# Causal attention and FFN of a two-layer network on one core: earlier stack loads, plan rate 1.1, values read in place, mask folded into half of the maxima; last hidden tile shared

## The diff under test

- The stack loads of the next group are issued behind the rows of the group's item 0 (all four heads) where the group is group 0 or an odd one, and behind items 1 and 2 in group 2; they wait for the earlier group's last scores of the second pass, no longer for its last output bank. In group 1 that is one item earlier.
- `RATE` of the plan goes from 1.0 to 1.1.
- The values of a group are not copied into `values_group`; the matmul reads `values` in place.
- Diagonal banks that hold one head (8 of the 11 of an item) lose the matmul that adds the causal mask; VectorE reads them with a fused add of a wide mask and maximum, which writes the sum to a tile that nobody reads.
- FFN: the last hidden tile holds the 42 columns of the linear half at column 0 and those of the gate at column 64, so it takes one product in place of two; GELU and the product with the linear half work on 42 rows. `hidden` keeps its 128 rows, and GpSimd clears its last tile once per FFN. The loads of `w1` are split in two each.

```diff
@@ -59,6 +59,8 @@
 HID = 682
 NHT = -(-HID // P)
 HLAST = HID - (NHT - 1) * P
+FULL = (NHT - 1) * P
+GATE_AT = 64
 
 
 
@@ -70,7 +72,7 @@
 
 TURN_LAG = 2
 ROWS_LAG = 4
-RATE = 1.0
+RATE = 1.1
 
 
 def first_pass_slots():
@@ -108,6 +110,7 @@
 
 
 SLOTS, SLOTS_TO = first_pass_slots()
+MASKED = [m for m, (n, what) in enumerate(SLOTS) if len(what) == 4 and what[1] == 1 and what[3] == ITEMS[n][1]]
 LAST_SLOT = {n: m for m, (n, what) in enumerate(SLOTS) if len(what) == 4}
 
 
@@ -566,14 +569,14 @@
     identf, identb = k["identf"], k["identb"]
     S = Stage(nc, k["pool"], " ".join(f"stack{g}" for g in range(1, NG)) + " "
               + " ".join(f"rows{n}" for n in range(len(ITEMS)))
-              + " causal ones_rows scored bank_read max_out max_split scores_kq exped pv_done cleared o_out values_in recip w_in")
+              + " causal ones_rows scored bank_read max_out max_split scores_kq exped pv_done cleared mask_in o_out recip w_in")
     SCORE, PV, FIRST_PASS, NFP = 0, 4, 5, 3
     with ExitStack() as ctx:
         sb = scratch(k, ctx)
         stacks = [stacks, (sb("stack_q", [P, NCH, GH, CH], BF16), sb("stack_k", [P, NCH, GH, CH], BF16))]
         probs = sb("probs", [P, 2, GH, CH])
-        vcur = sb("values_group", [P, 2, NT, GH, VW])
         osb = sb("o_dims", [P, CH])
+        wide_mask, unread = sb("wide_mask", [P, CH]), sb("masked_scores", [P, 2, CH])
         chunk_max = sb("chunk_max", [P, 2, GH, TPC, NCH])
         neg_max = sb("neg_max", [P, 2, GH * TPC])
         mT = sb("max_rows_f", [GH * TPC, 2, P])
@@ -589,12 +592,15 @@
                     for i in range(PARTS):
                         sp.dma_start(stacks[g % 2][0][KS + i:KS + i + 1, c, :, :], mrow[:, n % 2, i, :])\
                             .then_inc(S[f"rows{n}"], 16)
-                    turn = n % NCH - (g > 0)
-                    if g + 1 < NG and 0 <= turn < 2:
+                    items = (0,) if g % 2 or not g else (1, 2)
+                    if g + 1 < NG and n % NCH in items:
                         if g:
-                            sp.wait_ge(S["bank_read"], SLOTS.index((NCH * g - 1, "outputs")) + 1)
-                        for j in range(GH // 2):
-                            load_stack(sp, parts, stacks[(g + 1) % 2], g + 1, turn * GH // 2 + j, S[f"stack{g + 1}"])
+                            earlier = [s for s, step in enumerate(STEPS) if step[1] == g - 1]
+                            sp.wait_ge(S["scores_kq"], 2 * (earlier[-1] + 1))
+                        share = GH // len(items)
+                        first = items.index(n % NCH) * share
+                        for j in range(first, first + share):
+                            load_stack(sp, parts, stacks[(g + 1) % 2], g + 1, j, S[f"stack{g + 1}"])
                 sp.wait_ge(S["w_in"], 16)
 
             @block.gpsimd
@@ -640,8 +646,8 @@
                     for j in range(heads):
                         out = bank[:, j * width:(j + 1) * width]
                         ins = pe.matmul(out, sq[0:KS, c, j0 + j, i * P:(i + 1) * P], sk[0:KS, cc, j0 + j, 0:width],
-                                        start=True, stop=not diag, skip_group_check=True)
-                        if diag:
+                                        start=True, stop=not (diag and heads > 1), skip_group_check=True)
+                        if diag and heads > 1:
                             ins = pe.matmul(out[:, width - P:width], identb[:, :], k["mask_qk"][:, :], start=False,
                                             stop=True, skip_group_check=True)
                     ins.then_inc(S["scored"], 1)
@@ -649,8 +655,6 @@
                 def pv(s):
 
                     n, g, c, kt = STEPS[s]
-                    if n % NCH == kt == 0:
-                        pe.wait_ge(S["values_in"], g + 1)
                     if kt == 0:
                         if n == 0:
                             pe.wait_ge(S["cleared"], 1)
@@ -660,7 +664,7 @@
                         pe.wait_ge(S["causal"], DIAGONAL.index(s) + 1)
                     off = max(0, kt - TPC * c) * P
                     for j in range(GH):
-                        ins = pe.matmul(ps[32 * j:32 * j + VW, PV, off:CH], vcur[:, g % 2, kt, j, :],
+                        ins = pe.matmul(ps[32 * j:32 * j + VW, PV, off:CH], values[:, kt, g * GH + j, :],
                                         probs[:, s % 2, j, off:CH], start=(kt == 0), stop=(s in ITEM_END),
                                         skip_group_check=True)
                     ins.then_inc(S["pv_done"], 1)
@@ -726,12 +730,9 @@
             def _(dve):
 
                 dve.memset(ps[:, PV, :], 0.0).then_inc(S["cleared"], 1)
-
-                def values_of(g):
-                    if g >= 2:
-                        dve.wait_ge(S["pv_done"], len(STEPS) // NG * (g - 1) + 2)
-                    dve.tensor_copy(vcur[:, g % 2, :, :, :], values[:, :, g * GH:(g + 1) * GH, :])\
-                        .then_inc(S["values_in"], 1)
+                dve.memset(wide_mask[:, 0:CH - P], 0.0).then_inc(S["mask_in"], 1)
+                dve.tensor_copy(wide_mask[:, CH - P:CH], k["mask_qk"][:, :]).then_inc(S["mask_in"], 1)
+                dve.wait_ge(S["mask_in"], 2)
 
                 def read_bank(m):
                     n, what = SLOTS[m]
@@ -748,9 +749,18 @@
                     if n >= 2:
                         dve.wait_ge(S["max_out"], n - 1)
                     width = (i + 1) * P if cc == c else CH
-                    dve.tensor_reduce(chunk_max[:, n % 2, j:j + heads, i, cc],
-                                      bank[:, 0:heads * width].rearrange("p (h n) -> p h n", h=heads), AX.X,
-                                      ALU.max).then_inc(S["bank_read"], 1)
+                    if m in MASKED:
+                        at = MASKED.index(m)
+                        if at >= 2:
+                            dve.wait_ge(S["bank_read"], MASKED[at - 2] + 1)
+                        dve.tensor_tensor_reduce(out=unread[:, at % 2, 0:width], in0=bank[:, 0:width],
+                                                 in1=wide_mask[:, CH - width:CH], scale=1.0, scalar=-3e38, op0=ALU.add,
+                                                 op1=ALU.max, accum_out=chunk_max[:, n % 2, j, i, cc:cc + 1])\
+                            .then_inc(S["bank_read"], 1)
+                    else:
+                        dve.tensor_reduce(chunk_max[:, n % 2, j:j + heads, i, cc],
+                                          bank[:, 0:heads * width].rearrange("p (h n) -> p h n", h=heads), AX.X,
+                                          ALU.max).then_inc(S["bank_read"], 1)
                     if m == LAST_SLOT[n]:
                         dve.wait_ge(S["bank_read"], m + 1)
                         dve.tensor_reduce(neg_max[:, n % 2, :], chunk_max[:, n % 2, :, :, 0:c + 1]
@@ -788,14 +798,11 @@
                                       v[:, :, :, 0:D], r.to_broadcast([P, TPC, GH, D]), ALU.mult)\
                         .then_inc(S["bank_read"], 1)
 
-                values_of(0)
                 for m in steps_slots(-1):
                     read_bank(m)
                 for s, (n, g, c, kt) in enumerate(STEPS):
                     for m in steps_slots(s):
                         read_bank(m)
-                    if (n % NCH, kt) == (1, 4) and g + 1 < NG:
-                        values_of(g + 1)
                 for m in steps_slots(len(STEPS)):
                     read_bank(m)
     S.end()
@@ -1073,14 +1080,14 @@
 def ffn_weights(k, ctx):
 
     sb = scratch(k, ctx)
-    return dict(w1=sb("w1", [P, KT, 2, NHT * P]), w2=sb("w2", [P, NHT, C]), b1=sb("b1", [P, 2, NHT]), lg=sb("lg", [P, KT]),
+    return dict(w1=sb("w1", [P, KT, 2 * FULL + P]), w2=sb("w2", [P, NHT, C]), b1=sb("b1", [P, 2, NHT]), lg=sb("lg", [P, KT]),
                 lb=sb("lb", [P, KT]), b2=sb("b2", [P, C]), hs=sb("hs_f", [P, TPC, C]))
 
 
 def zero_ffn_padding(k, pool, F):
 
     done = k["ahead"]["w_zero"]
-    pool.memset(F["w1"][:, :, :, HID:NHT * P], 0.0).then_inc(done, 1)
+    pool.memset(F["w1"][:, :, 2 * FULL:2 * FULL + P], 0.0).then_inc(done, 1)
     pool.memset(F["w2"][:, NHT - 1, :], 0.0).then_inc(done, 1)
     pool.memset(F["b1"][:, :, :], 0.0).then_inc(done, 1)
 
@@ -1093,14 +1100,16 @@
     eng.wait_ge(ahead["w_zero"], 3)
     for i in (1, 0):
         for t in range(KT):
-            eng.dma_start(F["w1"][:, t, i, 0:HID], a["L1_ffn_w1"][l, t * P:(t + 1) * P, i * HID:(i + 1) * HID])\
-                .then_inc(ahead["w1_in"], 16)
+            w = a["L1_ffn_w1"][l, t * P:(t + 1) * P, i * HID:(i + 1) * HID]
+            eng.dma_start(F["w1"][:, t, i * FULL:(i + 1) * FULL], w[:, 0:FULL]).then_inc(ahead["w1_in"], 16)
+            at = 2 * FULL + i * GATE_AT
+            eng.dma_start(F["w1"][:, t, at:at + HLAST], w[:, FULL:HID]).then_inc(ahead["w1_in"], 16)
     with nc.allow_non_contiguous_dma(reason="small vectors, one element to a partition"):
         for i in range(2):
             v = row(a["L1_ffn_b1"])
```

(28 more changed lines are left out.)

## What the kernel has to compute

```python
# x: (2, 2048, 256) f32; four sublayers, each x = layernorm(x + f(x))
def causal(q, k, v):                       # sublayers 1 and 3: 16 heads of 16, 2048 tokens
    s = einsum('bhqd,bhkd->bhqk', q, k)    # sublayer 3 projects through a latent and has rotary
    s = where(tril, s, -inf)
    return einsum('bhqk,bhkd->bqhd', softmax(s), v) @ Wo
# sublayer 2: a linear layer on inputs and weights rounded to MXFP4 blocks
# sublayer 4: DEPTH = 2 layers of windowed attention (8 heads of 64, window 128), then
def ffn(h):                                # h: token-shifted, layer-normed; HID = 682
    a, g = split(h @ w1 + b1, 2)           # w1: 256 x 1364
    return (a * gelu(g)) @ w2 + b2         # w2: 682 x 256
```

## Baseline

| | us |
|---|---|
| median of 3 runs | 4441.09 (4441.04 to 4442.19) |
| the profiled execution, its own time | 4444.75 |
| its span | 4443.1 |
| PE busy | 3852.1 (87%) |
| DVE busy | 2924.3 (66%) |
| ACT busy | 2046.0 (46%) |
| POOL busy | 894.0 (20%) |

### Its profile

One profiled execution on the slowest core, in us unless ns is written; L12 is line 12 of the kernel. 1 busy time (PEld: TensorE's weight loads), 2 busy tenths in 40 slices (PEclk: granted clock), 3 DMA queues, 4 the chain that ended last, 5 costly groups with the idle time before them and its releaser, 6 DMA issues. The chain is left out here.

```text
span 4443.1 us, 60919 instructions
## 1 busy us (share of the span) xinstructions
PE 3852.1 (87%) x20308; PEld 1852.5 (42%) x20308; DVE 2924.3 (66%) x6609; ACT 2046.0 (46%) x3685; POOL 894.0 (20%) x800
## 2 busy tenths in 40 slices
PE   7898977898978989898969899579899699888989
PEld 6233334233334545454533333343333355454545
DVE  3987766887756652665349787659787566436643
ACT  2365642365645541455124566324566455315541
POOL 1101013101023321332230010150010333223322
PEclk8799988799989999999988999888999899999999
DMA  3212002212010010000031110021110100100000
GB/s 79 40 18 40 3 2 48 32 16 41 4 58 8 1 48 6 21 6 6 19 68 30 30 30 1 2 50 30 30 30 1 60 6 1 49 25 6 1 10 24
DMA packets 127249, 108.94 MB, mean 25 GB/s; under 512 B 38568, under 2 KB 120016, under 8 KB 125904
## 3 DMA queue, kind: packets, MB, share of 16 engines
q1 hardware_dynamic: 126928, 104.92, 11.6%
HBM read 41.15 MB, written 4.19 MB: 10 GB/s over the span
## 5 line engine op out<-in xcount | busy, mean ns | idle before, releaser
L751 DVE TENSOR_REDUCE chunk_max<-banks 128x1 f32<-128x512 f32 (+3 forms) x2240 | 1396.2, 669 | 188.9 <-PE banks L645 123.0
L718 ACT ACTIVATE probs<-banks 128x1024 f32<-128x1024 f32 (+3 forms) x1280 | 1083.0, 895 | 833.5 <-PE banks L686 829.6
L642 PE MATMUL banks<-stack_k,stack_q 96*128 96x512 bf16 (+3 forms) x2560 | 846.8, 377 | 137.2 <-DMA stack_k<-parts 55.0
L686 PE MATMUL banks<-stack_q,stack_k 99*128 99x512 bf16 (+3 forms) x2560 | 662.5, 350 | 11.3 <-ACT probs L718 11.3
L663 PE MATMUL banks<-probs,values_group 128*17 128x512 f32 (+3 forms) x5120 | 594.6, 536 | 16.7 <-ACT probs L718 13.9
L642 PEld LDWEIGHTS banks<-stack_k,stack_q 96*128 96x128 bf16 x2560 | 251.0, 100 | 803.5 <-DVE chunk_max L751 524.4
L609 POOL TENSOR_SCALAR_AFFINE_SELECT probs<-probs 128x512 f32<-128x512 f32 x256 | 162.9, 636 | 1749.2 <-ACT probs L718 1746.6
L1311 ACT ACTIVATE probs_l<-probs_l,nmax 128x256 f32<-128x256 f32 x512 | 255.8, 500 | 455.8 <-DVE nmax L1428 455.8
L1208 PE MATMUL banks<-k_blocks,qT 128*128 128x512 f32 x512 | 293.4, 656 | 109.4 <-issue 104.0
L1188 PE MATMUL banks<-wqkv,hT 128*128 128x512 f32 x768 | 368.2, 618 | 2.4 <-issue 2.4
L1596 PE MATMUL banks<-hnT,w 128*128 128x512 f32 x768 | 342.0, 606 | 3.5 <-ACT hnT L1619 3.5
(11 more groups left out here) (183 smaller groups left out, 4767.4 us busy)
## 6 DMA issues: line engine op xcount, KB each, us to landing
stack_q<-parts SPq DMA_DIRECT2D x384, 64.0 KB, 2.4
stack_k<-parts SPq DMA_DIRECT2D x384, 64.0 KB, 2.4
xpos<-in_c_xpos SPq DMA_DIRECT2D x4, 2048.0 KB, 8.3
wqkv<-in_L_ffn_wqkv SPq DMA_DIRECT2D x12, 512.0 KB, 11.7
w<-in_L_ffn_w SPq DMA_DIRECT2D x16, 341.0 KB, 4.0
x_tok<-in_L_attn_x SPq DMA_DIRECT2D x8, 512.0 KB, 5.9
rope<-in_c_rope SPq DMA_DIRECT2D x2, 2048.0 KB, 7.7
hs_f<-x_mid SPq DMA_DIRECT2D x16, 256.0 KB
```

The costliest lines, as they stand in the source:

```text
L642: ins = pe.matmul(out, sq[0:KS, c, j0 + j, i * P:(i + 1) * P], sk[0:KS, cc, j0 + j, 0:width], start=True, stop=not diag, skip_group_check= ...
L686: ins = pe.matmul(ps[:, SCORE + j, off:CH], keys, sq[0:KS + PARTS, c, j, off:CH], start=True, stop=True, skip_group_check=True)
L718: act.activation(probs[:, s % 2, 2 * half:2 * half + 2, off:CH], ps[:, SCORE + 2 * half:SCORE + 2 * half + 2, off:CH], ACT.Exp)\
L751: dve.tensor_reduce(chunk_max[:, n % 2, j:j + heads, i, cc], bank[:, 0:heads * width].rearrange("p (h n) -> p h n", h=heads), AX.X, ALU.ma ...
```

## A guess before measuring

TensorE was taken to bind attention's steps, VectorE only the lead-in, with a wait for stack loads as the largest term. 64 + 28 + 6 + 8 + 8 = 114 us off gave 4327 us, range 4285 to 4365.

## Timing with the edit

New time over old: 0.9774, so faster.

The median is 4340.52 us (4337.45 to 4344.07) against 4441.07 us (4439.8 to 4442.19) beside it: a ratio of 0.9774, 95% interval 0.9757 to 0.9791, or 100.5 us less. The profiled executions have spans of 4443.1 and 4335.9 us.

The account below looks back on a forecast made before the run.

Parts of the forecast that it names:

- the loads: Attention, group 2's first bank: the 13.74 us wait and the lower clock behind it go; 16 us per attention, 64 us.
- The masks: Attention's diagonal banks: 512 mask matmuls go, 23 us for TensorE; VectorE pays some 9 plus perhaps 8; net 6 us.
- adding the 81 ns to the instruction's own time: VectorE's fused mask reads: same cost per element as the reduction plus an 81 ns accumulator read, 41 us over all banks.
- The plan's rate: Rate 1.1 moves about 7 banks, 5 us of VectorE time, out of each attention's lead-in; 8 us gained in all.
- into fuller steps; I keep 2 us of each: Banks moved from each lead-in land in fuller steps; 2 us of each 5 us stays a gain.
- The values in place: Values' copies of 36.3 us go, but the new mask's set-up is held up beside GpSimd's memset likewise; 8 us gained.
- The FFN: The shared hidden tile drops 4 of 48 matmuls per chunk, 64 in all at 0.445 us each; 28 us.
- all on TensorE's path: FFN: the whole 28 us of the 64 dropped matmuls shortens TensorE's path.
- The sum of 114 us: Whole kernel: loads 64, FFN 28, masks 6, rate 8 and values 8 us off, giving 4327 us.

## Looking back

### Why the prediction was right, and which terms were off

In this section the "lead-in" of an attention is its first pass ahead of the first step of the second pass, the "steps" are what follows up to the last product with the values, and "the rest" is all outside attentions and FFNs; us are sums over the four attentions or FFNs of one profiled execution, unless said otherwise.

- **The main cause: a wait of TensorE for a DMA is gone.** In the kernel before, the first bank of group 2 waited 13.74 us for its stack loads, and so in each of the four attentions (55.0 us in four waits). The prediction put their end, with the slow clock behind it, at 64 us. With the new placement of the loads as the only change, the steps of attention shortened by 63.2 us, 15.81 in each, all in the item that held the wait, and the time fell by 71.8 us to 4369.83. The share beyond 13.74 us (2.1 us each) is the time at the lower clock that followed the idle: the granted clock was 0.50 in the first 2.8 us of work behind the wait and 0.85 in the next 4.0, which by an estimate loses 2.0 us; over the whole stretch its mean rose from 0.86 to 1.00. The order on the queue held too: group 2's loads were issued from 281.8 to 315.3 us in place of 309.1 to 345.4, for a bank that TensorE reaches at 333.5 us, and no other item moved by more than 0.01 us, so the rows of maxima were not held up. The loads also wait for less than before; what the earlier place and the relaxed wait are worth singly is not shown.
- **The masks: right sign, wrong size.** The prediction gave 23 us to TensorE and took 17 back for VectorE, on the ground that the fused read adds an accumulator read of 81 ns. With the masks put back on TensorE, the steps lengthened by 18.7 us and the lead-ins shortened by 1.0: the fused masks are worth 17.7 us by the stages (12.0 by the medians), not 6. The step that failed is adding the 81 ns to the instruction's own time: the read starts together with the next instruction, and a fused bank follows another every 0.61 us, just as a plain one does. TensorE's side was near: 108 of the 128 such matmuls of an attention lie in the steps, which at 0.057 us is 6.2 us, and 4.7 were measured.
- **The plan's rate: wrong.** The prediction saw 5 us leave each lead-in and kept 2 of them as a gain, 8 us in all. With the rate back at 1.0 the lead-ins lengthened by 16.3 us (4.1 each) but the steps shortened by 20.2 us (5.0 each): the new rate costs 3.9 us by the traces, and the medians (4330.68 against 4340.52 us) point the same way, with overlapping intervals. The step that failed is "into fuller steps; I keep 2 us of each", which puts the price of seven more banks in the steps at 3 us: it was 5.0. A bank more in a full step costs 0.23 to 0.25 us (3.05 against 2.80 us, and 4.10 against 3.87 where the step also holds transposed outputs), which would be 1.8 us. But the rate moves banks between items as well: four items hold 14 fewer and shorten by 1.3 us, eight hold 21 more and lengthen by 7.1 (the other four, with as many as before, shorten by 0.7). Why the first gain so little is not shown.
- **The values in place: the gain is there, and was spent at once.** The prediction said that the set-up of the new mask would be held up beside GpSimd's memset as the copy of the values at an attention's start had been, and counted 8 us as the gain all the same. The first half is so: with the values in place as the only change the lead-ins fell by 23.8 us, while in the whole change a cast of 0.16 us takes 5.97 us beside a memset of 6.92. With the memset ordered behind the cast the kernel took 4310.14 us, its lead-ins 22.8 us less. The 8 us are what failed: the twelve later copies of 0.7 us add up to about as much, but in the steps they had cost nothing (with the values in place alone the steps took 0.9 us more). What is left for this part, after loads, masks and rate are taken off the difference in attention (79.9 - 63.2 - 17.7 + 3.9), is 2.9 us, a remainder and not a measurement.
- **The FFN: 28 us predicted, 20.5 measured.** The 64 matmuls went, and the products of a chunk of 512 tokens shortened from 20.17 to 18.45 us; 16 times 1.72 is 27.5 us. The assumption "all on TensorE's path" failed in two chunks of sixteen, those in which GpSimd multiplies the next layer's tables: VectorE's normalise is stretched there from 1.4 to 5.62 us, before as after. The longer chunk had nearly hidden it (0.25 us of idle before), the shorter one does not (1.95 us of idle, and a granted clock of 0.67 in the 3.5 us of work behind it, where before it stayed at 1.00), which costs about 3.3 us each. When the table products were moved, that chunk fell from 34.34 to 31.06 us and the one they now met rose to 35.70.

The terms are 63.2 + 17.7 - 3.9 + 2.9 + 20.5 = 100.4 us. As 2.9 is a remainder, this only says again that attentions and FFNs are shorter by 79.9 + 20.5. That the medians differ by 100.5 is luck in part: the profiled executions differ by 107.2 us, as the rest was 7.0 us shorter too. Over eight kernels the rest varies by 12.5 us and follows the time that TensorE spends at half clock in it (352.6 us before, 341.2 after, 325.8 to 343.6 in the six others); what shifts that time is not shown.

The sum of 114 us was 13.6 above these terms, and that it came so close is luck as well: the masks were put 11.7 us too low, the rate 11.9, the FFN 7.5 and the values 5.1 us too high, the loads 0.8.

Two delays come from GpSimd and VectorE side by side. On this the Trainium skill, "SBUF — State Buffer", section "Who interferes with whom", states that a VectorE copy, cast or tensor-scalar in a two-port mode and a GpSimd instruction exclude each other for a whole instruction, and that on trn2 a `tensor_reduce` never contends. The traces agree: the cast ended 0.1 us after the memset, and with the memset ordered behind the cast the reductions beside it lost nothing.

### What to carry to other kernels

Look for a single long wait of the bounding engine for a DMA before counting instructions: 13.74 us in an item of 49.5 was worth more than all other parts together, and it went by issuing the loads one item earlier. Before an instruction of VectorE is removed or replaced at the start of a stage, see what runs beside it on GpSimd: here the copy of 6.9 us went, and a cast that takes 0.16 us alone stood in its place for 5.97. And a plan that evens out the load per step should be judged by the lead-in and the steps together; each alone said that the rate mattered, the sum that it did not help.

### What the runs showed of the hardware

- The accumulator read behind a fused add and maximum is listed at 81 ns but starts with the next instruction: 128x512 fused reads from PSUM follow each other every 0.61 us, plain reductions too.
- A GpSimd memset of 3x8192 bf16 (6.92 us) made a VectorE cast of 0.16 us take 5.97 us, and before a copy of 0.72 us take 6.92, but it held neither the reductions nor the fused reads from PSUM (128x512 every 0.61 us beside it).
- A tensor-scalar normalise of four instructions took 1.37 us alone, 5.62 us beside three GpSimd products of 2.4 us and 7.66 us beside four.
- After 1.95 us without work in the FFN the granted clock fell as well (0.67 over the next 3.5 us); after 0.25 us in the same place before it stayed at 1.00.
- In the stages outside attention and FFN, eight kernels with nearly the same work there took 1957.0 to 1969.5 us, with 325.8 to 352.6 us of it at half clock.
- After 13.74 us without work TensorE came back at the lower of its two levels (1.2 GHz, granted clock 0.50): matmuls of 128 columns then began every 0.11 us, against 0.06 us in the same place without the wait.
